# Cross-attention and routed feed-forward: the projection's later half moved behind the fourth unit, and the router's bank waits moved to the last product of the values

## The chip, the cores and the metric

The kernel runs on 1 core of one Trainium2 chip. The metric is device time in microseconds, the median of its runs.

## The reference

```python
x = x + xattn(layernorm(x), ctx, ctx, Wq, Wk, Wv, Wo)   # 16 heads of 64, softmax over 64 keys
x = x + ffn(layernorm(x), scale, centroids, up_w, down_w)
# x, ctx: 64 sequences of 64 tokens, 128 wide, float32
# ffn: xn = rms_norm(x) * scale
#      ids = argmin(dist2(xn, centroids))                # one of 8 experts for each token
#      h = xn @ up_w[ids]; a, g = split(h, 2)
#      out = (a * silu(g)) @ down_w[ids] + x
```

## The kernel before

The 4096 tokens are 32 tiles of 128, in 8 groups of 4 tiles; one tile is a step (s, with t = 0 to 3 its place in group g), and the two sequences of a tile stand side by side. In each step TensorE computes the scores of tile s, four units (512 tokens by 128 columns of queries or keys, each three products of split operands) and the values (two halves of three products) for what comes next, transposes the probabilities of tile s-1, attends with them, and projects tile s-2 in two halves of four products each (eight matmul records in the profile). Banks are shared: the units go through KV_BANK[0] and KV_BANK[1], the values through KV_BANK[1], and S_BANK[0] and S_BANK[1], which hold the scores, are lent in the same step to the transposed x (t=1), the normed rows and the dots (t=2) and the ranks (t=3). ScalarE, VectorE and GpSimd copy banks out and run the softmax, the norms and the router; every engine works in the fixed order of its own list, so an instruction behind a wait cannot pass it. The last group runs without units, and the routed feed-forward follows. The change acts on groups 0 to 6.

Of the kernel before, what the change touches and what calls it, by code (L numbers as in the profile page):

```python
# [22 lines left out]
GROUPS = TILES // TPG  # L23
# [38 lines left out]
def xattn_ffn(nc, x, ctx_t, wq, wk, wv, wo, scale, cent_t, up_w, down_w, out):  # L62
# [5 lines left out]
    with ExitStack() as es:  # L68
# [3 lines left out]
        def sem(name):  # L72
            return es.enter_context(nc.semaphore(name))
# [155 lines left out]
        x_hi_out = sem("x_hi_out")  # L229
        x_lo_out = sem("x_lo_out")  # L230
# [32 lines left out]
        dots_taken = sem("dots_taken")  # L263
        onehot_done = sem("onehot_done")
        ranks_ready = sem("ranks_ready")
        ranks_taken = sem("ranks_taken")
# [38 lines left out]
        def wait_unit(eng, g, u):  # L305

            if u in DVE_UNITS:
                eng.wait_ge(unit_dve_out, ON_DVE * g + sum(d <= u for d in DVE_UNITS))
            else:
                eng.wait_ge(unit_act_out, ON_ACT * g + u + 1 - sum(d <= u for d in DVE_UNITS))  # L310
# [7 lines left out]
        class Chain:  # L318
# [15 lines left out]
            def then(self, ins):  # L334
                self.mark(ins)
                self.wait()
# [260 lines left out]
        def _(pe):  # L597
# [59 lines left out]
            def attend_waits(s):  # L657

                pe.wait_ge(pt_out, 2 * s + 2)

            def scores_waits(s, g, t):
                pe.wait_ge(shifted, 2 * s)
                if t == 0:
                    pe.wait_ge(unit_act_out, ON_ACT * (g + 1))
                    pe.wait_ge(unit_dve_out, ON_DVE * (g + 1))
# [12 lines left out]
            def project(s, b2, half, then=None):  # L678
                if half == 0:
                    pe.wait_ge(o_out, 2 * s + 2)  # L680
                    if s > 0:
                        pe.wait_ge(x2_done, s)
                for j in range(4 * half, 4 * half + 4):
                    if then is not None and j == PAIRS - 1:
                        then()
                    last = mm(Y_BANK[:, 0:D], attended[:, b2, j, :], wo_sb[:, j, :],  # L686
                              start=(j == 0), stop=(j == PAIRS - 1), skip_group_check=True)
                if half:
                    last.then_inc(y_ready, 1)
# [59 lines left out]
            pe.wait_ge(v_act_out, 1)  # L749
            context_values(0, 0, 1)  # L750

            def after_waits(s, g, t):

                if s > 0:
                    attend_waits(s - 1)
                scores_waits(s + 1, g + (t + 1) // TPG, (t + 1) % TPG)

            def group(g, par, has_prev):
                for t in range(TPG):
                    s = TPG * g + t  # L760
                    valued = t >= 2 or has_prev
                    follows = t >= 1 or has_prev
                    first = UNITS_PER_STEP * t

                    def next_unit(place):
                        if place == 0:
                            if t or has_prev:

                                wait_unit(pe, g + 1 if t else g, (first - 1) % UNITS)  # L770
                        elif place == 1:
                            pe.wait_ge(v_dve_out, s + 1)
                        else:
                            wait_unit(pe, g + 1, first + place - 2 + place // 3)
                        unit(first + place, 1 - par, KV_BANK[1 if place == 1 else 0])

                    def next_values(half, then=None):
                        if half == 0:
                            wait_unit(pe, g + 1, first + 1)
                        else:  # L780
                            pe.wait_ge(v_act_out, s + 2)
                        if t < TPG - 1:
                            context_values(t + 1, par, half, then)
                        else:
                            context_values(0, 1 - par, half, then)

                    scores(t, par)
                    if t == 0:
                        pe.wait_ge(c_hi_out, g + 2)
                        pe.wait_ge(c_lo_out, g + 1)  # L790
                    next_unit(0)
                    if follows:
                        turn_probs(s - 1, (t + 1) % 2, 0)
                    next_unit(1)
                    if valued:
                        project(s - 2, t % 2, 0)
                    next_unit(2)
                    if valued:
                        project(s - 2, t % 2, 1)
                    if follows:  # L800
                        turn_probs(s - 1, (t + 1) % 2, 1)
                    if t == 1:
                        pe.wait_ge(shifted, 2 * s + 1)
                        turn_x(g + 1)
                    if t == 2 and has_prev:
                        pe.wait_ge(shifted, 2 * s + 1)
                        turn_normed(g - 1, 1 - par, S_BANK[0])
                    next_values(0)
                    next_unit(3)
                    if t == 2 and has_prev:  # L810
                        pe.wait_ge(shifted, 2 * s + 2)
                        dots(g - 1, S_BANK[1])
                    if t == 3 and has_prev:
                        pe.wait_ge(shifted, 2 * s + 1)
                        ranks(g - 1, S_BANK[0])
                    if t == 1:
                        pe.wait_ge(x_hi_out, g + 2)
                        pe.wait_ge(x_lo_out, g + 2)
                    if t == 2 and has_prev:
                        pe.wait_ge(dots_taken, g)  # L820
                    if t == 3 and has_prev:
                        pe.wait_ge(ranks_taken, g)
                    next_values(1, lambda: after_waits(s, g, t))
                    if follows:
                        attend(s - 1, (t + 3) % TPG, (t + 1) % 2)

# [30 lines left out]
            def up(q, e, then=None):  # L857
                pe.wait_ge(fxT_hi_out, q + 1)
                pe.wait_ge(fxT_lo_out, q + 1)
                for n in of_pair(q):  # L860
# [5 lines left out]
                    last.then_inc(up_ready, 1)  # L866

            groups(group)

# [3 lines left out]
            for t in range(TPG):  # L874
                s = TPG * last + t
# [25 lines left out]
            s = TILES - 1  # L901
# [245 lines left out]
        def _(dve):  # L1147
# [29 lines left out]
            def sum_up(s, b2):  # L1177
                dve.wait_ge(exp_done, s + 1)
                seq.then(v.tensor_reduce(total[:], soft[:, b2].rearrange("p a n k -> p (a n) k"), AX_X, ALU.add))  # L1179
                v.reciprocal(inv[:, b2], total[:]).then_inc(inv_found, 1)  # L1180
# [9 lines left out]
            def turned_x_rest(g):  # L1190
                dve.wait_ge(x_hi_out, g + 1)
                v.tensor_tensor(x_lo[:], S_BANK[0][:], x_hi[:].bitcast(F32), ALU.subtract).then_inc(x_lo_out, 1)  # L1192
# [15 lines left out]
            def gather_x2(g, par, tiles):  # L1208
                dve.wait_ge(x2_done, TPG * g + tiles[-1] + 1)
                gather(x2[:, par], stats2, tiles)  # L1210
# [67 lines left out]
            def group(g, par, has_prev):  # L1278
                for t in range(TPG):
                    s = TPG * g + t  # L1280
                    less_top(s, t % 2)
                    if t == 0:
                        dve.wait_ge(x_in, 16 * (g + 1))
                        measure_x(xin, g + 1)
                    if t == 3 and has_prev:
                        add_norms(g - 1)
                        choose(g - 1)
                    sum_up(s, t % 2)
                    if t >= 2:
                        add_residual(s - 2, g, t - 2, par)  # L1290
                    elif has_prev:
                        add_residual(s - 2, g - 1, t + 2, 1 - par)
                    if t == 1:
                        turned_x_rest(g + 1)
                    if t == 0 and has_prev:
                        gather_x2(g - 1, 1 - par, range(TPG - 1))
                    if t == 1 and has_prev:
                        measure_x2(g - 1, 1 - par, TPG - 1)
                    if UNITS_PER_STEP * t + 3 in DVE_UNITS:
                        unit_out(g + 1, UNITS_PER_STEP * t + 3, 1 - par, KV_BANK[0])  # L1300
                    values_out(s + 1, (t + 1) % TPG)
                    if t == 3 and has_prev:
                        places(g - 1, 1 - par)
                    if t == 0 and g == GROUPS - 2:
                        seq.mark(v.memset(pair_e[:], 0.0))
                        seq.mark(v.memset(used[:], 0.0))
                        seq.mark(v.memset(used_stride[:], float(REGION)))
                        seq.then(v.tensor_scalar(first_row[:], tile_no[:], float(P), None, ALU.mult))
# [79 lines left out]
            s = TPG * last  # L1388
# [99 lines left out]
```

## Time and profile before

| | before |
|---|---|
| median of 3 runs | 437.15 us (436.19 to 437.55) |
| profiled execution's own time | 437.49 us |
| its span in the profile | 435.4 us |
| TensorE matmul busy | 388.9 us, 89% |
| VectorE busy | 272.6 us, 63% |
| ScalarE busy | 245.1 us, 56% |
| GpSimd busy | 239.1 us, 55% |
| mean granted TensorE clock | 0.976 of full speed |

Busy shares are of the span. A group of matmuls is pipelined, so that its busy time overlaps with that of the group behind it; the start of one group less the start of the next is what a group takes in its place. In a timeline the time in brackets is how long the engine stood idle before a line, with what released it.

### The profile page before, as it was taken

The page shows a single profiled execution, that of the slowest core. Times are in us where ns is not written, and L with a number is a line of the kernel's source. Part 1 is how long each engine was busy: PE and PEld are TensorE (multiplying, and loading weights), DVE is VectorE, ACT ScalarE, POOL GpSimd, SP SyncE. Part 2 cuts the span into 40 slices and gives each one's busy share as a digit, 9 for nine tenths or more (in the row PEclk, how much of TensorE's full clock was granted, in tenths as well). Part 3 has the DMA queues.
Part 4 walks back from the last instruction along what each step waited for, and adds up shares of the span by engine and source line. Part 5 has one row for each costly group of instructions (what it writes and reads, how often), then busy time and mean ns, then how long its engine had stood idle before and what let it go on. Part 6 is the DMA issues. An engine that isn't in the chain of part 4 may idle for free.

```text
span 435.4 us, 14505 instructions
## 1 busy us (share of the span) xinstructions
PE 388.9 (89%) x6016; PEld 322.5 (74%) x6016; DVE 272.6 (63%) x727; ACT 245.1 (56%) x516; POOL 239.1 (55%) x243
## 2 busy tenths in 40 slices
PE   8989999989998998999999999999987887179990
PEld 4667878868887887788888887888876776068870
DVE  3485676568657773886587668657776768325440
ACT  5647656655666565666665664666555553125540
POOL 4432226827683766386655837582515528756563
PEclk9999999999999999999999999999999999679996
DMA  8910101011110111011111001002404201555300
GB/s 266 330 28 26 37 17 50 26 51 52 50 51 26 53 50 50 27 53 50 51 50 50 7 23 53 2 27 84 162 4 123 79 0 69 178 150 157 85 31 8
DMA packets 23647, 29.21 MB, mean 67 GB/s; under 512 B 2803, under 2 KB 17653, under 8 KB 23456
## 3 DMA queue, kind: packets, MB, share of 16 engines
q1 hardware_dynamic: 19648, 21.00, 15.8%
q0 software_dynamic: 2832, 6.50, 4.4%
q8 instruction: 48, 0.79, 0.8%
q10 hardware_dynamic: 1104, 0.79, 0.6%
q14 instruction: 15, 0.12, 0.1%
HBM read 18.63 MB, written 10.11 MB: 66 GB/s over the span
## 4 chain that ended last, share of the span: by engine, by line
PE 78%; DVE 7%; ACT 5%; issue 3%; POOL 2%; DMA 2%; ACTq 1%; SPq 0%; POOLq 0%
PE bank L621 19%; PE bank L686 13%; PE bank L629 11%; PE bank L673 7%; PE bank L639 7%; PE bank L652 6%; PE bank L864 6%; PE bank L845 4%; PE bank L853 2%; PE bank L702 1%; POOL soft L512 1%; ACT turned L984 1%; DVE x_lo L1192 1%; DVE total L1179 1%; PE bank L694 1%
## 5 line engine op out<-in xcount | busy, mean ns | idle before, releaser
L512 POOL TENSOR_TENSOR soft<-soft,inv 128x1024 f32<-128x1024 f32 x32 | 60.9, 1903 | 90.4 <-DVE inv L1180 90.4
L971 ACT COPY qk<-bank 128x512 f32<-128x512 f32 x104 | 60.5, 584 | 34.6 <-PE bank L621 32.2
L686 PEld LDWEIGHTS bank<-wo_sb,attended 128*128 128x128 f32 x512 | 66.5, 191 | 8.1 <-ACT attended L989 2.0
L686 PE MATMUL bank<-wo_sb,attended 128*128 128x128 f32 x512 | 67.6, 275 | 1.9 <-ACT attended L989 1.6
L629 PE MATMUL bank<-rounded 128*128 128x512 f32 x192 | 62.0, 426 | 5.8 <-ACT rank L1004 1.6
L989 ACT COPY attended<-bank 128x512 f32<-128x512 f32 x64 | 34.4, 589 | 56.2 <-PE bank L673 56.2
L1173 DVE TENSOR_REDUCE top<-bank 128x8 f32<-128x512 f32 x64 | 43.7, 684 | 34.5 <-PE bank L639 34.5
L621 PE MATMUL bank<-rounded,parts 128*128 128x512 f32 x192 | 58.0, 416 | 1.9 <-ACT qk L971 1.2
L621 PE MATMUL bank<-x_hi,parts 128*128 128x512 f32 x128 | 53.2, 424 | 0.2 <-ACT qk L971 0.2
L579 POOL DMA_INDIRECT out<-qk x39 | 38.1, 976 | 21.4 <-DVE qk L1382 13.3
L1179 DVE TENSOR_REDUCE total<-soft 128x16 f32<-128x1024 f32 x32 | 38.9, 1215 | 17.0 <-ACT soft L980 16.9
L984 ACT COPY turned<-bank 128x512 f32<-128x512 f32 x64 | 37.2, 590 | 21.0 <-PE bank L652 21.0
L1174 DVE TENSOR_TENSOR soft<-bank,top 128x512 f32<-128x512 f32 x64 | 44.3, 692 | 2.2
L629 PEld LDWEIGHTS bank<-rounded 128*128 128x128 f32 x192 | 31.3, 189 | 18.9 <-issue 7.4
L652 PE MATMUL bank<-ident,soft 128*128 128x128 f32 x256 | 37.7, 273 | 3.6 <-POOL soft L512 3.6
L673 PEld LDWEIGHTS bank<-turned,values 64*64 64x64 f32 x2048 | 32.8, 134 | 10.0 <-issue 9.6
L639 PE MATMUL bank<-qk 64*64 64x64 f32 x2048 | 36.6, 218 | 3.8 <-issue 3.8
L621 PEld LDWEIGHTS bank<-rounded,parts 128*128 128x128 f32 x192 | 32.8, 189 | 9.3 <-ACT qk L971 2.0
L673 PE MATMUL bank<-turned,values 64*64 64x64 f32 x2048 | 37.2, 221 | 0.0
L639 PEld LDWEIGHTS bank<-qk 64*64 64x64 f32 x2048 | 33.4, 135 | 4.9 <-issue 4.9
L531 POOL DMA_INDIRECT sorted_rows<-rows,place_u x32 | 31.9, 995 | 8.6 <-issue 8.5
L652 PEld LDWEIGHTS bank<-ident,soft 128*128 128x128 f32 x256 | 30.6, 141 | 8.1 <-POOL soft L512 4.1
(152 smaller groups left out, 662.5 us busy)
## 6 DMA issues: line engine op xcount, KB each, us to landing
qk<-sorted_rows SPq DMA_DIRECT2D x39, 130.0 KB, 2.1
ctxT<-ctx_t SPq DMA_DIRECT2D x8, 256.0 KB, 2.7
upw<-up_w SPq DMA_DIRECT2D x1, 2048.0 KB, 12.6
up_high<-fxT SPq DMA_DIRECT2D x8, 256.0 KB, 3.2
parts<-up_high SPq DMA_DIRECT2D x1, 2048.0 KB, 8.7
xin<-x SPq DMA_DIRECT2D x7, 256.0 KB, 3.0
xres<-x SPq DMA_DIRECT2D x7, 256.0 KB, 2.9
out<-qk POOLq DMA_INDIRECT x39, 2.3
```

The source lines that it names most:

```text
L512: nc.gpsimd.tensor_tensor(rows_of, rows_of, inv[:, b2].unsqueeze(2).to_broadcast([P, HEADS, SEQ]), ALU.mult).then_inc(normed, 1)
L621: last = mm(bank[:, :], w[:, at], c, start=(n == 0), stop=(n == 2))
L629: last = mm(KV_BANK[1][:, :], c[:, par, at], w[:, half], start=(n == 0), stop=(n == 2))
L639: last = mm(S_BANK[odd][c * SEQ:(c + 1) * SEQ, (2 * i + b) * SEQ:(2 * i + b + 1) * SEQ], qk[r, par, PAIRS + 2 * i + c, at], qk[r, par, 2 * ...
L652: last = nc.tensor.transpose(bank[:, i * P:(i + 1) * P], soft[:, b2, half, 2 * i:2 * i + 2].rearrange("p b k -> p (b k)"), ident[:])
L673: last = mm(O_BANK[b][p * HD:(p + 1) * HD, j * SEQ:(j + 1) * SEQ], values[r, slot, h * HD:(h + 1) * HD], turned[r, b2, p, j * SEQ:(j + 1) ...
L686: last = mm(Y_BANK[:, 0:D], attended[:, b2, j, :], wo_sb[:, j, :], start=(j == 0), stop=(j == PAIRS - 1), skip_group_check=True)
L971: copy(qk[:, par, u, :], bank[:]).then_inc(unit_act_out, 1)
L984: copy(turned[:, b2, half], bank[:]).then_inc(pt_out, 1)
L1173: seq.then(v.tensor_reduce(top[:, odd], bank, AX_X, ALU.max))
L1174: v.tensor_tensor(soft[:, b2, odd], bank, top[:, odd].unsqueeze(2).to_broadcast([P, PAIRS, SEQ]), ALU.subtract).then_inc(shifted, 1)
L1179: seq.then(v.tensor_reduce(total[:], soft[:, b2].rearrange("p a n k -> p (a n) k"), AX_X, ALU.add))
```

## The change

On TensorE, the second half of project(s - 2) moves from behind the third unit to behind the fourth (next_unit(3)). The waits for x_hi and x_lo (t=1), the taken dots (t=2) and the taken ranks (t=3) move from ahead of the second half of the values to ahead of its third product; that of t=1 is now skipped where g is the last group. On VectorE, turned_x_rest moves ahead of add_residual.

```diff
--- before.py
+++ after.py
@@ -749,11 +749,19 @@
             pe.wait_ge(v_act_out, 1)
             context_values(0, 0, 1)
 
-            def after_waits(s, g, t):
+            def after_waits(s, g, t, has_prev=False):
 
                 if s > 0:
                     attend_waits(s - 1)
                 scores_waits(s + 1, g + (t + 1) // TPG, (t + 1) % TPG)
+
+                if t == 1 and g < GROUPS - 1:
+                    pe.wait_ge(x_hi_out, g + 2)
+                    pe.wait_ge(x_lo_out, g + 2)
+                if t == 2 and has_prev:
+                    pe.wait_ge(dots_taken, g)
+                if t == 3 and has_prev:
+                    pe.wait_ge(ranks_taken, g)
 
             def group(g, par, has_prev):
                 for t in range(TPG):
@@ -795,8 +803,6 @@
                     if valued:
                         project(s - 2, t % 2, 0)
                     next_unit(2)
-                    if valued:
-                        project(s - 2, t % 2, 1)
                     if follows:
                         turn_probs(s - 1, (t + 1) % 2, 1)
                     if t == 1:
@@ -807,20 +813,15 @@
                         turn_normed(g - 1, 1 - par, S_BANK[0])
                     next_values(0)
                     next_unit(3)
+                    if valued:
+                        project(s - 2, t % 2, 1)
                     if t == 2 and has_prev:
                         pe.wait_ge(shifted, 2 * s + 2)
                         dots(g - 1, S_BANK[1])
                     if t == 3 and has_prev:
                         pe.wait_ge(shifted, 2 * s + 1)
                         ranks(g - 1, S_BANK[0])
-                    if t == 1:
-                        pe.wait_ge(x_hi_out, g + 2)
-                        pe.wait_ge(x_lo_out, g + 2)
-                    if t == 2 and has_prev:
-                        pe.wait_ge(dots_taken, g)
-                    if t == 3 and has_prev:
-                        pe.wait_ge(ranks_taken, g)
-                    next_values(1, lambda: after_waits(s, g, t))
+                    next_values(1, lambda: after_waits(s, g, t, has_prev))
                     if follows:
                         attend(s - 1, (t + 3) % TPG, (t + 1) % 2)
 
@@ -1286,12 +1287,12 @@
                         add_norms(g - 1)
                         choose(g - 1)
                     sum_up(s, t % 2)
+                    if t == 1:
+                        turned_x_rest(g + 1)
                     if t >= 2:
                         add_residual(s - 2, g, t - 2, par)
                     elif has_prev:
                         add_residual(s - 2, g - 1, t + 2, 1 - par)
-                    if t == 1:
-                        turned_x_rest(g + 1)
                     if t == 0 and has_prev:
                         gather_x2(g - 1, 1 - par, range(TPG - 1))
                     if t == 1 and has_prev:
```

## Rows read from the trace of the kernel before

**Rows 1.** Timeline, third step of a group, all engines: start, length, engine, line, operation.
```profile
246.93 1.05 PE L686 MATMUL bank<-wo_sb,attended 128*128 128x128 f32 x8
246.93 1.29 POOL L472 TENSOR_TENSOR rows<-rows,scale_b 128x512 f32<-128x512 f32 x1
...
247.82 0.60 PE L652 MATMUL bank<-ident,soft 128*128 128x128 f32 x4
...
248.37 0.63 PE L694 MATMUL bank<-ident,rows 128*128 128x128 f32 x4
...
251.46 0.50 PE L629 MATMUL bank<-rounded 128*128 128x512 f32 x1 [0.27 <-ACT dot L994]
```

**Rows 2.** Timeline of VectorE, second step of a group.
```profile
279.31 0.23 DVE L1206 TENSOR_TENSOR x<-bank,xres 128x128 f32<-128x128 f32 x1
...
280.59 0.28 DVE L1153 BATCH_NORM_STATS2 stats<-x 128x6 f32<-128x128 f32 x1
```

**Rows 3.** Timeline of TensorE, second step of a group: the fourth unit.
```profile
279.81 0.86 PE L621 MATMUL bank<-rounded,parts 128*128 128x512 f32 x3
```

## The prediction

> TensorE bounds the kernel where the change acts: it works through each step in order, a step takes about 10 us, and the idle stretches between its groups are 0.3 us or less. So what counts is which waits it meets.
>
> The change takes short waits away. At t=2 TensorE stands 0.27 us for the copy of the dots [rows 1]; with that wait at the last product of the values, two products cover it. The first half of the values no longer meets its copy at t=0 (about 0.1 us), nor x_lo at t=1 (0.3 us). At t=3 I expect nothing: there the last product already waits for VectorE's copy of the fourth unit (261.23 us, 0.68 long), which stays behind add_residual.
>
> What it adds lies at t=2. The later half (eight matmul records) takes 0.89 us (246.93 to 247.82), and it stands ahead of turn_normed. GpSimd ends the normed rows at 246.93 + 1.29 = 248.22 us and TensorE starts their transposes at 248.37, though the transposes of probabilities begun at 247.82 need only 0.36: it already waits 0.15 to 0.2 us [rows 1]. Without the 0.89 us in front it only waits longer, and pays the projection afterwards. Nor do the rows come earlier. At t=1 add_residual ran at 279.31 and the statistics at 280.59 [rows 2]; with the projection behind the fourth unit, it ends about where that unit ended (279.81 + 0.7 = 280.5) [rows 3], so the residual falls at 280.6 and the statistics at 280.8, 0.25 us later. The gain at t=1 is lost in the same wait.
>
> Sum for a group with a predecessor: 0.89 + 0.25 - 0.27 = 0.87 at t=2, less 0.1 at t=0, plus perhaps 0.05 at t=3: 0.8 us. Six such groups give 4.8 us; the first group gives back about 0.5. That is 437.15 + 4.3 = 441.4 us.
>
> The strongest way to the other side: if the gap before turn_normed is not the wait for GpSimd, and the rows were there long before, only the gains are left, 0.7 us in each of six groups and 0.4 in the first, and the kernel takes 432.6 us.
>
> I predict 441.3 us, between 438.9 and 443.2, with chances 0.05 faster, 0.06 within 0.3%, 0.89 slower.

## The result and the profile after

The changed kernel takes 447.13 us (median of 4 runs, 445.44 to 451.30), beside 436.67 us before: a ratio of 1.0255, 95% interval 1.0219 to 1.0291, so 10.5 us slower. Timed once more in other runs it took 445.83 us beside 435.68 us, a ratio of 1.0239 (1.0205 to 1.0274). The forecast was 441.3 us.

| | before | after |
|---|---|---|
| profiled execution's own time | 437.49 us | 446.08 us |
| its span | 435.4 us | 444.3 us |
| TensorE matmul busy | 388.9 us | 388.8 us |
| start of the last tile's scores | 324.94 us | 332.92 us |
| from there to the end | 110.5 us | 111.4 us |

The matmuls are the same (6016) and the time between them is more, nearly all of it in the loop. These are the waits of TensorE from 60 to 370 us, before and then after (line and what it waited for: us in total, times, longest; "issue" is a stop in which TensorE waited for nothing that this view names).

```profile
PE bank L639 <- issue: 3.8, 3, 1.4
PE bank L652 <- POOL soft L512: 3.6, 3, 1.3
...
PE bank L629 <- ACT rank L1004: 1.6, 6, 0.3
PE bank L629 <- ACT dot L994: 1.6, 6, 0.3
```

```profile
PE bank L694 <- POOL rows L472: 9.7, 6, 1.6
PE bank L639 <- issue: 4.9, 4, 2.0
...
PE bank L629 <- DVE qk L1185: 3.0, 6, 0.5
...
PE bank L621 <- ACT qk L972: 1.6, 5, 0.3
```

The waits of ScalarE's copies (rank, dot), which the change aimed at, are gone: 3.2 us. In their place stand 9.7 us in front of the transposes of the normed rows (six times 1.6), 3.0 us in front of the values and 1.6 us in front of the fourth unit.

The timeline of the changed kernel shows the third step of a group, as [rows 1] did before (start, length, engine, line, operation).

```profile
251.42 0.60 PE L652 MATMUL bank<-ident,soft 128*128 128x128 f32 x4
...
252.21 1.27 POOL L472 TENSOR_TENSOR rows<-rows,scale_b 128x512 f32<-128x512 f32 x1
...
253.63 0.63 PE L694 MATMUL bank<-ident,rows 128*128 128x128 f32 x4 [1.61 <-POOL rows L472]
...
255.48 1.05 PE L686 MATMUL bank<-wo_sb,attended 128*128 128x128 f32 x8
...
256.37 0.96 PE L702 MATMUL bank<-centT,xnT 128*128 128x8 f32 x8
```

TensorE stands from 252.0 us (251.42 + 0.60) until GpSimd has ended the rows (252.21 + 1.27 = 253.48), and then still has the projection to do, from 255.48. In the step before, which answers to [rows 2] and [rows 3], the projection ends late for VectorE:

```profile
243.48 0.85 PE L621 MATMUL bank<-rounded,parts 128*128 128x512 f32 x3
...
244.17 1.05 PE L686 MATMUL bank<-wo_sb,attended 128*128 128x128 f32 x8
...
244.98 0.94 PE L629 MATMUL bank<-rounded 128*128 128x512 f32 x3
245.26 0.29 DVE L1207 TENSOR_TENSOR x<-bank,xres 128x128 f32<-128x128 f32 x1 [0.76 <-PE bank L686]
245.59 0.29 DVE L1154 BATCH_NORM_STATS2 stats<-x 128x6 f32<-128x128 f32 x1
```

And this is the end of the fourth step, all engines. Before, VectorE's add_residual came right behind the reciprocal there, and its copy of the fourth unit behind that:

```profile
260.91 0.25 DVE L1180 RECIPROCAL inv<-total 128x16 f32<-128x16 f32 x1
261.08 0.23 DVE L1206 TENSOR_TENSOR x<-bank,xres 128x128 f32<-128x128 f32 x1
261.23 0.68 DVE L1184 COPY qk<-bank 128x512 f32<-128x512 f32 x1
```

In the changed kernel:

```profile
264.61 0.59 ACT L972 COPY qk<-bank 128x512 f32<-128x512 f32 x1
...
265.26 0.49 PE L621 MATMUL bank<-x_hi,parts 128*128 128x512 f32 x1 [0.31 <-ACT qk L972]
...
266.06 1.05 PE L686 MATMUL bank<-wo_sb,attended 128*128 128x128 f32 x8
...
266.65 0.25 DVE L1181 RECIPROCAL inv<-total 128x16 f32<-128x16 f32 x1
...
267.15 0.29 DVE L1207 TENSOR_TENSOR x<-bank,xres 128x128 f32<-128x128 f32 x1 [0.25 <-PE bank L686]
...
267.36 0.68 DVE L1185 COPY qk<-bank 128x512 f32<-128x512 f32 x1
...
268.29 0.47 PE L629 MATMUL bank<-rounded 128*128 128x512 f32 x1 [0.51 <-DVE qk L1185]
```

The fourth unit waits for ScalarE's copy of the third, the projection follows the unit, VectorE's add_residual follows the projection, its copy of the fourth unit follows add_residual, and the last product of the values follows that copy.

The length of a step is read from one start of the scores (L639) to the next. In one undisturbed group, one without a stop for issue (from 232.48 us before, 237.32 after):

| | t=1 | t=2 | t=3 | t=0 of the next | four steps |
|---|---|---|---|---|---|
| before | 9.86 | 11.00 | 10.10 | 9.32 | 40.28 |
| after | 9.51 | 12.24 | 10.61 | 9.08 | 41.44 |

### The profile page after: what moved, and what is told of

Read it like the earlier page. It is cut to its first block, busy times and chain, and to the rows that moved or that the text cites. A ratio compares the mean times of both kernels' runs of the same rounds, so it can differ in the third digit from the quotient of the medians.

```text
span 444.3 us, 14493 instructions
## 1 busy us (share of the span) xinstructions
PE 388.8 (87%) x6016; PEld 324.7 (73%) x6016; DVE 273.5 (62%) x727; ACT 241.2 (54%) x516; POOL 238.8 (54%) x243
## 4 chain that ended last, share of the span: by engine, by line
PE 65%; POOL 10%; DVE 8%; ACT 8%; issue 4%; DMA 2%; ACTq 1%; POOLq 0%; SPq 0%
PE bank L621 16%; PE bank L686 10%; PE bank L629 8%; PE bank L865 7%; PE bank L673 6%; PE bank L639 5%; PE bank L652 4%; PE bank L846 4%; POOL root L453 2%; ACT qk L972 2%; PE bank L854 2%; POOL rows L472 2%; ACT soft L981 2%; PE bank L702 1%; POOL rows L470 1%
## 5 line engine op out<-in xcount | busy, mean ns | idle before, releaser
L639 PE MATMUL bank<-qk 64*64 64x64 f32 x2048 | 37.0, 218 | 4.9 <-issue 4.9
L639 PEld LDWEIGHTS bank<-qk 64*64 64x64 f32 x2048 | 33.7, 135 | 6.2 <-issue 6.2
```

Of the source, the lines that this page charges most:

```text
L639: last = mm(S_BANK[odd][c * SEQ:(c + 1) * SEQ, (2 * i + b) * SEQ:(2 * i + b + 1) * SEQ], qk[r, par, PAIRS + 2 * i + c, at], qk[r, par, 2 * ...
```

## The experiments

### Only the waits moved

```diff
 # before, with (shortened: each wait stands here on one line)
-                    if t == 1: pe.wait_ge(x_hi_out, g + 2); pe.wait_ge(x_lo_out, g + 2)
-                    if t == 2 and has_prev: pe.wait_ge(dots_taken, g)
-                    if t == 3 and has_prev: pe.wait_ge(ranks_taken, g)
-                    next_values(1, lambda: after_waits(s, g, t))
+                    next_values(1, lambda: after_waits(s, g, t, has_prev))   # the waits stand in after_waits
```

> Only the four waits of TensorE are moved to the third product of the values; the projection and VectorE's order are those of before. Theory (the placement of the projection is the whole loss): a group of four steps loses nothing and the 0.27 us at t=2 goes; the 0.27 us gained at t=1 is lost again in front of the transposes of the normed rows, as these end 15.74 us after the scores of t=1 whatever TensorE does; t=3 stays at 10.09 us, since its last product waits for VectorE's copy of the fourth unit. Together 0.3 us in each of six groups and 0.3 to 0.5 in the first: about 2.2 us faster than before, 434.5 us. Rival (the waits in the middle of an accumulation, or the other order of waits, cost TensorE time): as slow as or slower than before, with t=3 at 10.6 us as in the changed kernel.

Measured: 435.14 us beside 436.52, a ratio of 0.9965 (0.9937 to 0.9993). In the undisturbed group the steps take 9.76, 10.68, 10.21 and 9.33 us, together 39.98, 0.3 less than before. The moved waits are no cost but a small gain, and the rival falls. The expectation of 434.5 us was 0.6 too low, and its stops for issue are 5.0 us in all against 3.8 before. One detail was missed: t=3 takes 10.2 us rather than 10.09. The last product now stands alone behind VectorE's copy, which ends at the same place (260.96 + 0.68 = 261.64):

```profile
260.52 0.73 PE L629 MATMUL bank<-rounded 128*128 128x512 f32 x2
261.90 0.47 PE L629 MATMUL bank<-rounded 128*128 128x512 f32 x1 [0.65 <-DVE qk L1185]
```

### The projection back in its old place at t=2

```diff
 # after, with
                     next_unit(2)
+                    if valued and t == 2:
+                        project(s - 2, t % 2, 1)
                     if follows:
                         turn_probs(s - 1, (t + 1) % 2, 1)
...
                     next_unit(3)
-                    if valued:
+                    if valued and t != 2:
                         project(s - 2, t % 2, 1)
```

> The changed kernel with the projection's later half in its old place at t=2 alone. Theory: the idle time in front of the transposes of the normed rows falls from 1.61 us to about 0.7, the transposes start as late as they did (16.3 us after the scores of t=1), and the 0.89 us of the projection behind them goes: t=2 takes 11.35 to 11.45 us instead of 12.24; six groups give 5 us, so about 442 us where the changed kernel takes 447. Rival (the loss is in t=3, in stalls of the instruction stream or in the clock behind the loop): at most 1 us faster than the changed kernel.

Measured: 437.90 us beside 436.52 of before, a ratio of 1.0036 (1.0016 to 1.0057). Of the 2.4 to 2.6% that the change costs, 0.4% is left. The wait is half as long,

```profile
247.67 0.63 PE L694 MATMUL bank<-ident,rows 128*128 128x128 f32 x4 [0.73 <-POOL rows L472]
```

the transposes start 16.30 us after the scores of t=1 (231.37), as in the changed kernel (16.31), and t=2 takes 11.37 us instead of 12.24. The theory's 0.87 us a step holds, and the rival falls. The time fell by 8 to 9 us where 5 were expected, and that is partly luck: the last tile's scores start at 325.10 us, 7.8 us sooner than in the changed kernel, 5.2 us of it by the six steps and 2.6 since this kernel has shorter stops for issue, 2.3 us instead of 4.9 (the first of its waits, from 60 to 328 us):

```profile
PE bank L694 <- POOL rows L472: 4.4, 6, 0.7
...
PE bank L639 <- issue: 2.3, 3, 1.0
```

### The projection back in its old place at t=3

The edit is the one above with t == 3 and t != 3.

> The changed kernel with the projection's later half in its old place at t=3 alone. Theory (at t=3 the chain fourth unit, projection, VectorE's add_residual, VectorE's copy of the fourth unit, last product of the values sets the end of the step): add_residual again starts right behind the reciprocal, and t=3 takes 10.1 us instead of 10.61; six groups give 3 us, so about 444 us where the changed kernel takes 447. Rival (t=3 is longer because t=2 ends later, or because of the moved wait for the ranks): t=3 stays at 10.6 us and the time does not move.

Measured: 445.34 us beside 436.52, a ratio of 1.0218 (1.0171 to 1.0264), and t=3 takes 10.20 us instead of 10.61, while t=2 stays at 12.25. In VectorE's timeline add_residual is again right behind the reciprocal, without a wait for TensorE:

```profile
266.06 0.25 DVE L1183 RECIPROCAL inv<-total 128x16 f32<-128x16 f32 x1
266.23 0.23 DVE L1209 TENSOR_TENSOR x<-bank,xres 128x128 f32<-128x128 f32 x1
266.37 0.68 DVE L1187 COPY qk<-bank 128x512 f32<-128x512 f32 x1
```

So 0.4 us of the 0.5 at t=3 come from the projection; the other 0.1 is the one seen where only the waits were moved. Six steps make 2.5 us. The last tile's scores start only 1.5 us sooner (331.38): in one step (t=0 of the last but one group of the loop) this kernel has a stop for issue of 1.11 us that the changed kernel has not, and the step takes 10.50 us instead of 9.08. By the times alone the gain (1.8 us against the first four runs of the changed kernel, 0.5 against its second six) would not be told from nothing; the steps show it.

### GpSimd's last operation left out

```diff
 # after, in scaled(), for the six groups of the loop
-                nc.gpsimd.tensor_tensor(to, xl[:], per_row(root2[:, 1, :]), ALU.mult).then_inc(rows_rooted, 1)
-                pool.wait_ge(rows_rooted, g + 1)
-                nc.gpsimd.tensor_tensor(to, to, scale_b[:].unsqueeze(1)..., ALU.mult).then_inc(xn_done, 1)
+                nc.gpsimd.tensor_tensor(to, xl[:], per_row(root2[:, 1, :]), ALU.mult).then_inc(xn_done, 1)
```

> The changed kernel without GpSimd's last operation on the normed rows (the multiplication by scale, 1.27 us) in the six groups of the loop, so the router there sees rows without scale; the rest is as in the changed kernel. Theory (at t=2 TensorE waits for GpSimd's chain alone): the idle time of 1.61 us in front of the transposes of the normed rows shrinks to about 0.35 us, t=2 takes 10.95 to 11.0 us instead of 12.24, and six groups give 7.6 us: about 438.5 us beside 446. Rival (something else releases those transposes, ScalarE's or VectorE's work on the scores): t=2 stays near 12.2 us.

Measured, in one run: 436.18 us, where 438.5 was expected. The wait is 0.26 us and t=2 takes 10.90 us:

```profile
246.74 0.63 PE L698 MATMUL bank<-ident,rows 128*128 128x128 f32 x4 [0.26 <-POOL rows L470]
```

Taking 1.27 us out of GpSimd's chain takes 1.34 us out of TensorE's step, and t=1, t=3 and t=0 keep their lengths (9.51, 10.61 and 9.08 us). The wait is for GpSimd's chain. The rest of the time, behind the loop, is not comparable to the last few tenths, since the router there saw other rows.

### The projection, and VectorE's order, as before at t=1

```diff
 # after, with the edit above for t == 1 and t != 1, and in VectorE's group
-                    if t == 1:
-                        turned_x_rest(g + 1)
                     if t >= 2:
                         add_residual(s - 2, g, t - 2, par)
                     elif has_prev:
                         add_residual(s - 2, g - 1, t + 2, 1 - par)
+                    if t == 1:
+                        turned_x_rest(g + 1)
```

> The changed kernel with the projection's later half, and VectorE's order of add_residual and turned_x_rest, as before at t=1 alone. Theory (at t=1 the late projection makes VectorE's add_residual and statistics late, and with them GpSimd's normed rows of t=2): the transposes of the normed rows start 15.9 us after the scores of t=1 instead of 16.31; t=1 takes 9.76 us instead of 9.51, t=2 takes 11.57 instead of 12.24; together 0.42 us less in each of six groups, so 2.5 us faster than the changed kernel in the loop. Rival (the rows end late for a reason of GpSimd's own, or as its work of t=0 and t=1 starts late): t=1 and t=2 together stay at 21.75 us and the time does not move.

Measured: the steps as expected, 9.76 and 11.56 us, and the transposes at 251.19 - 235.33 = 15.86 us after the scores of t=1. The wait is 0.92 us:

```profile
251.19 0.63 PE L694 MATMUL bank<-ident,rows 128*128 128x128 f32 x4 [0.92 <-POOL rows L472]
```

So what moved at t=1 makes the rows 0.4 us later, and the rival falls. Projection and VectorE's order were put back together; that the projection is what counts is read from the changed kernel's timeline, where the addition waits 0.76 us for it. The time moved less than expected: 444.95 us beside 445.83 of the changed kernel, timed with it, where 2.5 us were expected. The last tile's scores start at 331.64 us, 1.0 us sooner. Most of the missing 1.6 us stands in the stops for issue, 6.0 us instead of 4.6 (the first of its waits, from 60 to 330 us, and then those of the changed kernel in its second profile):

```profile
PE bank L639 <- issue: 6.0, 5, 1.7
PE bank L694 <- POOL rows L472: 5.5, 6, 0.9
```

```profile
PE bank L694 <- POOL rows L472: 9.7, 6, 1.6
PE bank L639 <- issue: 4.6, 4, 1.7
```

One step here (t=3 of the fifth group with a predecessor) takes 12.45 us instead of 10.61, with this in it:

```profile
258.80 0.81 PE L639 MATMUL bank<-qk 64*64 64x64 f32 x40 [1.61 <-issue]
```

### The changed kernel once more

> The changed kernel as it is, once more. Theory (what the steps lose, 1.17 us in each of six groups less 1 us in the first, and 1 to 2 us of stalls and tail): steps of 9.07, 9.52, 12.24 and 10.60 us again, and a median 8 to 9 us above before, since the median of 10.5 us above rests on four runs that scatter over 6 us. Rival (something beyond the steps, the clock of the part behind the loop, takes 2 us more in most runs): again 10 us or more above before, with the same steps in the loop.

Measured: 445.83 us (443.79 to 448.00, 6 runs) beside 435.68, 10.2 us more, with the same steps (9.08, 9.52, 12.25 and 10.60 us) and a span of 444.0 us in the profile. By its number the rival is right: the cost is 10 us and not 8 to 9. Of the cause that it named only a part shows: from the last tile's scores to the end this profile has 111.3 us, 0.9 more than before and not 2, as the first had; the lower clock is in that part (last section). The estimate of 8 to 9 came from comparing profiled executions, and that of before (437.49 us) was 0.8 us above the median of its runs, while that of after (446.08) was 1.05 below.

## Why the prediction was wrong

Main cause, shown: the later half of the projection was the work that TensorE did in the third step of a group (t=2) while GpSimd ended the normed rows. Moved behind the fourth unit, it stands behind the transposes that wait for these rows; TensorE idles 1.6 us in each of six groups and then does the projection all the same. With the projection back in its old place at t=2 alone, that step fell from 12.24 to 11.37 us and the kernel from 447.13 us (445.83 in later runs) to 437.90, where before takes 436.52; 5.2 us of this are the six steps, and 2.6 are shorter stops for instructions, which is luck. With GpSimd's last operation on the rows (1.27 us) left out instead, the wait fell to 0.26 us, the step to 10.90 and the time to 436.18 us.

The direction and this cause were forecast; the size was not: 4.3 us forecast, 10.5 measured. The steps t=1 and t=2 make 5.3 us of the loss, t=3 makes 3.1, and t=0 and the first group give back 1.4 and 0.4. Term by term, with the four steps t=0 to 3 (each from one start of the scores to the next) of a group without a stop for instructions; a unit is one of the four groups of products of queries or keys in a step:

- t=1 and t=2 together: forecast 0.89 for the projection behind the wait, plus 0.25 for rows that end later, less 0.27 for the wait on the dots, 0.87 us in all. Measured -0.35 + 1.24 = 0.89 us. That the sum held is luck in part, as two errors cancelled. The transposes started 16.31 us after the scores of t=1 instead of 15.89, 0.42 later and not 0.25. The forecast had VectorE's addition of the residual 7.84 us after the start of the step's scores (280.6 less 272.76, where the step began) and the statistics 0.2 behind it; in the changed kernel the addition started at 7.94 us (245.26 less 237.32), when the record of the projection had ended (244.17 + 1.05 = 245.22), and the statistics 0.33 behind it. With the projection and VectorE's order back at t=1 alone, the transposes started at 15.86 us again. The part that was taken too large is what follows the transposes: 5.44 us to the next scores, against 4.97 before, so 0.47 and not 0.62.
- t=3, the step of the prediction that failed: it put next to nothing there, "perhaps 0.05", as the last product of the values already waited for VectorE's copy of the fourth unit, and that copy would stay behind add_residual, VectorE's addition of the residual to the projection. It does, but add_residual itself became late. The fourth unit, now nearer to the third, waits 0.31 us for ScalarE's copy of the third; the projection follows at 266.06, ends at 267.11, and add_residual starts at 267.15 instead of right behind the reciprocal (266.65 + 0.25). The step grew by 0.51 us. With the projection back at t=3 alone it took 10.20 us instead of 10.61; the other 0.1 belongs to the moved waits, as the kernel with only these has 10.21. Six times 0.46 us are 2.8 us that the forecast lacked. With them it would have said 444.1 us, still 3 short.
- t=0: forecast a gain of 0.1, measured 0.24 us (9.32 to 9.08). Six times the difference gives back 0.8 us. The gain comes with the moved projection and not with the moved waits: with only the waits moved the step still took 9.33 us.
- The first group: forecast a gain of 0.5, measured 0.4.
- Not in the sum at all: 8.0 us lie between the starts of the last tile's scores (324.94 and 332.92). Six groups at 1.16 make 7.0, less 0.4 for the first; About 1.4 are left. They lie in the steps in which TensorE stops for instructions: these stops were 3.8 us in all before and 4.9 after, the longest 1.4 and 2.0 us, where the prediction had no idle stretch of over 0.3 us. Behind the loop 0.9 us are added, by the clock, as the last section shows.
- The rest: 8.0 + 0.9 = 8.9 us is the difference of the two profiled spans, 8.6 that of the two executions' times. The medians differ by 10.5, since the profiled execution of before was 0.8 us above its median and that of after 1.05 below. The first four runs of the changed kernel scatter over 6 us (445.44 to 451.30) where those of before beside them scatter over 2.3 (435.30 to 437.55); in later runs it was 4.2 us (6 runs) against 3.2 and 4.0 (11 and 19 runs). In its ten runs the time goes with the mean granted clock: 445.44 and 443.79 us at 0.980 and 0.977, and the longest of each set, 451.30 and 448.00 us, at 0.967 and 0.971. Which of the two leads to the other was not tried.

The moved waits were rightly held for a gain that is partly lost again: alone, they made the kernel take 435.14 us where before took 436.52.

That the projection, whose inputs were ready (its first half was already done), could not fill the wait agrees with the Trainium skill, TensorE: Matmul & The Clock Gate, section "The mechanism", which says that matmuls keep the order of the program in their starts and their ends. The same page, section "Step-by-step: what each phase is for", says that the drain of a matmul overlaps the fill of the next. Here the next group of matmuls started at 244.98 us and VectorE, which needed the projection's result, only at 245.26; how much of these 0.28 us is the drain, no run here shows.

## What to carry to other kernels

Work that stands ahead of a wait is its cover: before moving it behind, look at when the producer of the awaited data ends, not at the idle time that the wait shows now: here the profile showed none in front of the transposes, and 1.6 us once the cover was gone and the rows came 0.4 us later. Then follow each consumer of the moved work through its own engine's order: here an addition of 0.23 us, held up behind the projection, delayed a copy and a chain of statistics on the same engine, and through them two waits of TensorE. And compare medians with medians: two profiled executions, each about 1 us off its kernel's median, hid 1.9 of these 10.5 us.

## What the runs showed of the hardware

TensorE stood idle in some steps for nothing that the profile's views name ("issue"), in the midst of the scores, whose matmuls wait for nothing between them. In all this was 3.8 us (before), 4.9 and 4.6 (changed kernel, two profiles), and 6.0, 5.2, 5.0, 4.5 and 2.3 us in the five others, which differ by a few lines. Most of these stops stand at the same places of the program: with 14 matmuls of one step's scores left in all of them, with 6 left (8 before) in a later one, with 27 left (29 before) in a third, which the kernel with the projection back at t=2 does not have; others, with 5, 19 or 40 left, show in some kernels only. This one is in both profiles of the changed kernel, 2.02 and 1.74 us long:

```profile
176.65 0.68 PE L639 MATMUL bank<-qk 64*64 64x64 f32 x27 [2.02 <-issue]
```

For a change of 2 us in a kernel like this one, such stops are as large as the effect, so the lengths of undisturbed steps tell more than the total.

The granted clock was full in the loop in both kernels. Behind the loop both fall to half (1.2 GHz) for 13.7 us and once more at the end. The changed kernel also fell to half for 3.4 us near 364 us, where before did not (windows of the changed kernel: length, busy time and count of PE, PEld, DVE, ACT and POOL, granted clock, DMA share, GB/s):

```profile
362.00:363.00 1.00, 0.15 (x1) 0.16 (x2) 1.00 (x6) 0.00 (x0) 0.00 (x0) 1.00 0.00 0
363.00:364.00 1.00, 1.00 (x9) 1.00 (x10) 0.93 (x4) 0.00 (x0) 0.00 (x0) 0.91 0.00 0
364.00:365.00 1.00, 1.00 (x6) 1.00 (x5) 0.74 (x5) 0.00 (x0) 0.00 (x0) 0.50 0.00 0
```

TensorE had been busy for 0.15 us from 362 to 363, worked through the next microsecond, and the clock fell within that one; it then ran 6 matmuls in a microsecond where it had run 9. This fall makes that stretch 1.5 us longer, but a wait for VectorE behind it takes nearly all of it up. What is left, 0.9 us, comes from the long stretch at half clock. It ends 62.3 us after the start of the last tile's scores before (387.3 us), and 65.0 us after it in the changed kernel (397.9 us), and so takes in matmuls that ran at full clock before:

```profile
387.02 0.60 PE L864 MATMUL bank<-parts,fxT 128*128 x1
...
388.63 0.38 PE L831 MATMUL bank<-ident,qk 128*128 128x128 f32 x2
```

```profile
394.87 0.78 PE L865 MATMUL bank<-parts,fxT 128*128 x1
...
397.58 0.56 PE L832 MATMUL bank<-ident,qk 128*128 128x128 f32 x2
```

The same products take 1.61 us before and 2.71 in the changed kernel. The other profiles agree: the three with the fall near 364 us (the changed kernel twice, and the one with t=1 as before) have 111.3 to 111.6 us from the last tile's scores to the end, the five without it 110.3 to 111.0. No run changed the clock alone.
